# A second attention in three PSUM banks: pieces in turn with the scores, 64-byte slots, and a spreading DMA issued by ScalarE

## The edit

The bank E is given to the probabilities, which have three banks now. They are used in turns of five places a step, four for scores and one for a piece, so each piece waits for the exponential that last read its bank, and the score that follows in that bank waits for whoever reads the piece. ScalarE and VectorE take their part of a piece at the beginning of a step and no longer after its second score, and VectorE makes the slots before the gates. ScalarE waits for its copy of the turned maxima and issues the spreading DMA itself. A slot is 16 integers, 64 bytes, all with the token's number: the list is filled by one DMA of 2 MB out of memory that later holds weights, and the loads of slots are 64 bytes a partition. The store of finished rows comes later in SyncE's order. Three blocks (`moe_0`, `attention_1`, `experts_1`) end without GpSimd's drain.

```diff
-        block = ctx.enter_context(nc.Block())
+        block = ctx.enter_context(nc.Block(no_gpsimd_drain=True))
...
+SLOT = 16
-    NBANK, NPB = 3, 2
+    NBANK, NPB = 3, 3
-        spare = sb("f_spare", [P, 2, P], I32)
+        spare = m.W[:, 0:SLOTS // P * SLOT].bitcast(I32).rearrange("p (r s a) -> p r s a", r=SLOTS // P // P, a=SLOT)
-        src = sb("f_src", [P, CT], I32)
+        src = sb("f_src", [P, CT, SLOT], I32)
-        O, X, E = NBANK + NPB, NBANK + NPB + 1, NBANK + NPB + 2
+        O, X = NBANK + NPB, NBANK + NPB + 1
+        ROUND = CT * NB
+        def p_bank(s, j):
+            return NBANK + ((HG + 1) * s + j) % NPB
+        def bank_of(q):
+            return p_bank((q + 3 * CT) % ROUND, HG)
+        def turn_before(s, j):
+            at = (HG + 1) * s + j
+            for back in range(1, 2 * NPB):
+                step, place = divmod(at - back, HG + 1)
+                if p_bank(step % ROUND, place) == p_bank(s, j):
+                    return step, place
...
+                if isinstance(n, int) and n == LEAD - 1 and w == 0:
+                    sp.wait_ge(spare_out, 32)
...
-            def spread(k, g):
-                pool.wait_ge(mT_out, k + 1)
-                apart(m, pool)
-                pool.dma_start(qs[g][KS:KS + MR, :, :],
-                               mT[KS:KS + MR, :].unsqueeze(1).to_broadcast([MR, HG, S])).then_inc(mT_spread, 16)
...
                     pool.indirect_dma_start(m.slots1, bass.IndirectOffsetOnAxis(ap=dst[:, a, j:j + 1], axis=0),
-                                            src[:, j:j + 1], None).then_inc(scattered, 16)
+                                            src[:, j, :], None).then_inc(scattered, 16)
...
+            def piece_read(s, n, done):
+                if s < 0:
+                    s, n, done = s + ROUND, n - 1, done[1:] + [False]
+                for q, b in piece(s, n, done):
+                    if q in (0, 1):
+                        pe.wait_ge(aT_out, 2 * b + q + 1)
+                    elif q in (2, 3):
+                        pe.wait_ge(x_done, 2 * b + q - 1)
+                    elif q in (7, 8):
+                        pe.wait_ge(hT_out, 2 * b + q - 6)
+                    elif q == 9:
+                        pe.wait_ge(lg_done, b + 1)
+                    elif q == 14:
+                        pe.wait_ge(pos_used, 2 * b + 2)
+            def piece_bank_free(s, n, k, b, scores, done):
+                if scores:
+                    step, place = turn_before(s, HG)
+                    assert step == s
+                    pe.wait_ge(p_done, STEPS * k + HG * b + place + 1)
+                    return
...
-            def probability_scores(k, g, b, j):
+            def probability_scores(k, g, b, j, s, n, done):
...
-                at_least(pe, p_done, STEPS * k + before(NPB, g, x))
-                pe.matmul(ps[:, NBANK + turn(NPB, g, x), :], ks[g][0:KS + MR, j, b * P:(b + 1) * P], qs[g][0:KS + MR, j, :],
+                step, place = turn_before(s, j)
+                if place == HG:
+                    piece_read(step, n, done)
+                else:
+                    at_least(pe, p_done, STEPS * k + HG * (b - s + step) + place + 1)
+                pe.matmul(ps[:, p_bank(s, j), :], ks[g][0:KS + MR, j, b * P:(b + 1) * P], qs[g][0:KS + MR, j, :],
                           start=True, stop=True).then_inc(z_done, 1)
...
                     for q, batch in piece(CT * w + b, n, done):
+                        if q in PE_PIECES:
+                            back, tb = lagged(b, LAG_T)
+                            piece_bank_free(CT * w + b, n, k - back, tb, live[back], done)
...
-            def maxima_parts_out(k):
+            def maxima_parts_out(k, g):
                 act.wait_ge(mT_done, k + 1)
                 at_least(act, mT_spread, 16 * k)
                 act.activation(mT[KS:KS + MR, :], ps[KS:KS + MR, X, 0:S // 2].bitcast(BF16), ACT.Copy).then_inc(mT_out, 1)
+                act.wait_ge(mT_out, k + 1)
+                act.dma_start(qs[g][KS:KS + MR, :, :],
+                              mT[KS:KS + MR, :].unsqueeze(1).to_broadcast([MR, HG, S])).then_inc(mT_spread, 16)
...
-        idx = [sb(f"d_idx{g}", [P, 1], I32) for g in range(NBUF)]
+        idx = [sb(f"d_idx{g}", [P, SLOT], I32) for g in range(NBUF)]
```

More of the change, by code:

```diff
@@ L1448, in lagged, with turn, before @@
             return -((b - lag) // CT), (b - lag) % CT
[L1450 to L1457, removed]
+        def turn(g, x):
+            return (STEPS * g + x) % NBANK
+        def before(g, x):
+            return 0 if g == 0 and x < STEPS * NB % NBANK else x - NBANK + 1
+        ROUND = CT * NB
[9 more added lines that the diff above has]
+                    return step, place
         def piece(s, n, done):
@@ L1491, in _ @@
             sp.wait_ge(made, 1)
-            sp.dma_start(m.slots1[0:SLOTS, :].rearrange("(p r s) a -> p r (s a)", p=P, s=2 * P)[:, 0:1, :],
-                         spare[:, :, :].rearrange("p r s -> p (r s)").unsqueeze(1)).then_inc(spare_out, 16)
-            sp.dma_start(m.slots1[SLOTS:SLOTS + P, :].rearrange("s a -> a s"), spare[0:1, 0, :]).then_inc(spare_out, 16)
+            sp.dma_start(m.slots1[0:SLOTS, :].rearrange("(p s) a -> p (s a)", p=P),
+                         spare.rearrange("p r s a -> p (r s a)")).then_inc(spare_out, 16)
+            sp.dma_start(m.slots1[SLOTS:SLOTS + P, :].rearrange("(s b) a -> b s a", b=1), spare[0:1, 0]).then_inc(spare_out, 16)
             sp.wait_ge(zeroed, 1)
@@ L1525, in part @@
                     load_v((w + 1) % NB, n + (w + 1) // NB, (w + 1) % NB)
+                if w == 3 and done[2]:
+                    sp.wait_ge(row_done, n - 1)
+                    sp.dma_start(m.rows1[bass.ds((n - 2) * S, S), :].rearrange("(t p) n -> p t n", p=P), row[:, :, :])\
+                      .then_inc(row_out, 16)
                 if live[2] and not (isinstance(k, int) and k + 2 >= GROUPS):
@@ L1559, in _ @@
             pool.wait_ge(preset, 1 + PARTS)
-            pool.iota(spare[:, :, :], pattern=[[0, 2], [1, P]], base=T, channel_multiplier=0).then_inc(made, 1)
+            pool.iota(spare, pattern=[[0, SLOTS // P // P], [1, P], [0, SLOT]], base=T, channel_multiplier=0).then_inc(made, 1)
             pool.memset(zero[:, :], 0.0).then_inc(zeroed, 1)
@@ L1610, in scatter @@
                     apart(m, pool)
-                    pool.tensor_copy(src[:, :], tokid[:, bass.ds(b * CT, CT)]).then_inc(src_done, 1)
+                    pool.tensor_copy(src[:, :, :], tokid[:, bass.ds(b * CT, CT)].unsqueeze(2).to_broadcast([P, CT, SLOT]))\
+                        .then_inc(src_done, 1)
                     if isinstance(b, int) and b == 0:
@@ L1625, in part @@
                     pool.tensor_tensor(rstd[:, :], ve[:, :], m.minus_half[:, 0:CT], ALU.pow).then_inc(rstd_done, 1)
-                if live[1]:
-                    spread(k - 1, (w - 1) % NB)
                 if live[0]:
@@ L1644, in maxima_scores @@
                 x = HG * b + j
-                at_least(pe, max_done, STEPS * k + before(NBANK, g, x))
-                pe.matmul(ps[:, turn(NBANK, g, x), :], qs[g][0:KS, j, b * P:(b + 1) * P], ks[g][0:KS, j, :],
+                at_least(pe, max_done, STEPS * k + before(g, x))
+                pe.matmul(ps[:, turn(g, x), :], qs[g][0:KS, j, b * P:(b + 1) * P], ks[g][0:KS, j, :],
                           start=True, stop=True).then_inc(s_done, 1)
-            def probability_scores(k, g, b, j):
+            def piece_read(s, n, done):
[18 more added lines that the diff above has]
+                    return
+                pe.wait_ge(p_done, STEPS * GROUPS)
+                for back in range(1, NPB + 1):
+                    if p_bank((s - back) % ROUND, HG) == p_bank(s, HG):
+                        piece_read(s - back, n, done)
+            def probability_scores(k, g, b, j, s, n, done):
                 if b == 0 and j == 0:
@@ L1690, in sums_rows @@
                 last.then_inc(oT_done, 1)
+            PE_PIECES = (0, 1, 2, 3, 7, 8, 9, 14)
             def att_turned(b, h):
[L1693 to L1698, removed]
+                pe.wait_ge(att_done, NB * (b + 1))
                 for d in range(DT):
                     for j in range(HT):
-                        last = pe.transpose(ps[:, E, (HT * d + j) * P:(HT * d + j + 1) * P],
+                        last = pe.transpose(ps[:, bank_of(h), (HT * d + j) * P:(HT * d + j + 1) * P],
                                             att[:, HT * h + j, d * P:(d + 1) * P], m.ident[:, :])
@@ L1708, in projected @@
                         pe.wait_ge(w_in, 32)
-                    pe.wait_ge(aT_out, 2 * b + 2)
-                else:
-                    pe.wait_ge(x_done, 2 * b + 1)
+                pe.wait_ge(aT_out, 2 * b + h + 1)
                 for j in range(HT):
                     for d in range(DT):
-                        last = pe.matmul(ps[:, E, j * D:(j + 1) * D], attT[:, d, (HT * h + j) * P:(HT * h + j + 1) * P],
```

(82 more changed lines are left out.)

## The program it belongs to

```python
# second layer; ctx has the shape of x; 16 heads of 16 numbers; E = 8 experts, H = 704
h = _layernorm(x)
q = (h @ Wq.T + bq); k = (ctx @ Wk.T + bk); v = (ctx @ Wv.T + bv)      # split into heads
weights = jax.nn.softmax(jnp.einsum('bhnd,bhmd->bhnm', q, k) * 16 ** -0.5, axis=-1)
x = x + jnp.tanh(g_xattn[1]) * (jnp.einsum('bhnm,bhmd->bhnd', weights, v) @ Wo.T)
h = _layernorm(x)
scores = jax.nn.softmax(h @ Wg.T, axis=-1)
w, idx = jax.lax.top_k(scores, 2)
w = w / (w.sum(axis=-1, keepdims=True) + 1e-20)
y = sum over the two chosen experts of w * (silu(h @ W1[e].T) * (h @ W3[e].T)) @ W2[e].T
x = x + jnp.tanh(g_ffn[1]) * y
```

## Baseline

| | before |
|---|---|
| median of three runs | 1985.36 us (1977.7 to 1987.84) |
| profiled execution, its own time | 1968.24 us |
| its span | 1966.4 us |
| TensorE busy | 1659.2 us (84%) |
| VectorE busy | 932.2 us (47%) |
| ScalarE busy | 691.4 us (35%) |
| GpSimd busy | 514.2 us (26%) |
| TensorE busy of 80 us, 1020 to 1100 us | 75.36 us |
| VectorE, ScalarE busy in the same stretch | 61.46 us, 50.20 us |
| TensorE busy of 560 us, 1400 to 1960 us (experts) | 556.64 us |

### One profiled run, no edit

How to read it: one execution, slowest core, us unless ns; L and a number is a source line. 1 busy time by engine, 2 the same in 40 slices (tenths; PEclk the granted TensorE clock), 3 DMA queues, 4 the chain that set the end, 5 groups by cost and what they waited for, 6 DMA issues and landing times. The chain is left out here.

```text
span 1966.4 us, 28343 instructions
## 1 busy us (share of the span) xinstructions
PE 1659.2 (84%) x7445; PEld 970.7 (49%) x7446; DVE 932.2 (47%) x2261; ACT 691.4 (35%) x1411; POOL 514.2 (26%) x607
## 2 busy tenths in 40 slices
PE   7997559577639769998899899718999999999998
PEld 4665436355525422333333333315666666666665
DVE  3656778300017768777768686222223222232222
ACT  2221111133315526665556566402222222222222
POOL 0001100377740111112212221322323323233232
PEclk9998569889759969999999999958999999999999
DMA  3003230267758993458456564411112122121121
GB/s 134 32 22 155 99 97 0 66 157 164 158 127 247 314 235 78 94 133 122 117 109 130 105 127 96 127 17 25 31 29 33 30 30 32 27 33 30 30 32 25
DMA packets 166719, 179.51 MB, mean 91 GB/s; under 512 B 32257, under 2 KB 142242, under 8 KB 165634
## 3 DMA queue, kind: packets, MB, share of 16 engines
q1 hardware_dynamic: 138722, 143.69, 28.4%
q0 software_dynamic: 26944, 34.69, 10.8%
q10 hardware_dynamic: 992, 0.40, 0.1%
HBM read 113.42 MB, written 63.66 MB: 90 GB/s over the span
## 5 line engine op out<-in xcount | busy, mean ns | idle before, releaser
L1866 DVE TENSOR_REDUCE t_nm<-t_ps 128x1 f32<-128x512 f32 x512 | 322.9, 684 | 117.8 <-PE t_ps L1646 106.8
L2202 PE MATMUL d_ps<-W,d_xT 128*128 x1136 | 368.4, 467 | 1.2 <-ACT d_xT L2254 1.2
L1792 ACT ACTIVATE t_pr<-t_ps 128x512 f32<-128x512 f32 x512 | 281.5, 598 | 163.4 <-PE t_ps L1656 152.0
L2293 DVE SCALAR_TENSOR_TENSOR d_a<-d_th,d_ps 128x352 f32<-128x352 f32 x142 | 74.0, 521 | 462.5 <-ACT d_th L2263 359.0
L2202 PEld LDWEIGHTS d_ps<-W,d_xT 128*128 128x128 f32 x1136 | 205.5, 191 | 116.0 <-issue 26.2
L1656 PE MATMUL t_ps<-W 108*128 108x512 bf16 x512 | 201.6, 396 | 38.4 <-DMA W<-t_mT 25.0
L1646 PE MATMUL t_ps<-W 96*128 96x512 bf16 x512 | 206.4, 406 | 21.4 <-DMA W<-qk 18.8
L2241 PE MATMUL d_ps<-W,d_bT 128*128 (+1 forms) x852 | 213.9, 393 | 1.7 <-issue 0.8
L2156 POOL DMA_INDIRECT d_xg<-rows,d_idx x71 | 70.2, 988 | 415.1 <-DMA d_idx<-slots 365.5
L2241 PEld LDWEIGHTS d_ps<-W,d_bT 128*128 128x128 f32 (+1 forms) x852 | 150.1, 189 | 46.8 <-issue 29.4
L1665 PE MATMUL t_ps<-t_pr,t_va 128*32 128x512 f32 x1024 | 141.6, 627 | 0.0
(11 more groups left out here) (240 smaller groups left out, 2270.8 us busy)
## 6 DMA issues: line engine op xcount, KB each, us to landing
e_w<-in_w SPq DMA_DIRECT2D x128, 128.0 KB, 2.8
qk<-p_part SPq DMA_DIRECT2D x96, 128.0 KB, 3.2
W<-qk SPq DMA_DIRECT2D x64, 192.0 KB, 4.2
acc<-b_zero SPq DMA_DIRECT2D x8, 1024.0 KB, 10.7
p_acc<-acc SPq DMA_DIRECT2D x16, 512.0 KB, 5.6
v_heads<-p_v SPq DMA_DIRECT2D x8, 1024.0 KB, 5.3
W<-qk SPq DMA_DIRECT2D x64, 128.0 KB, 4.2
t_va<-v_heads SPq DMA_DIRECT2D x32, 256.0 KB, 5.2
```

The costliest lines, as they stand in the source:

```text
L1792: act.activation(pr[:, x % NPR, :], ps[:, NBANK + turn(NPB, g, x), :], ACT.Exp, scale=float(HD) ** -0.5)\
L1866: dve.tensor_reduce(nm[u][:, x:x + 1], ps[:, turn(NBANK, g, x), :], AX.X, ALU.max, negate=True)\
L2202: last = pe.matmul(ps[:, HB + 2 * half + w, 0:HH], xT[u][:, d, :], m.W[:, bass.ds(off + ((w * DT + d) * H2 + half * HH), HH)], start=(d == ...
L2293: dve.scalar_tensor_tensor(a[:, half, :], th[:, half, :], 1.0, ps[:, HB + 2 * half, 0:HH], ALU.add, ALU.mult)\
```

## Timing with the edit

The kernel now needs 3.5% less time.

The changed kernel takes 1911.93 us (median of four runs, 1910.87 to 1914.11) against 1981.53 us before, a ratio of 0.9654 with a 95% interval of 0.961 to 0.9698. The profiled execution took 1911.95 us, its span is 1910.1 us.

A forecast was written before the change was run, and what follows sets the result against it. The prediction took TensorE to set the pace in the second attention and to bind the experts. It summed 20 (spread) + 18 (bank) + 14 (tail) - 3 (issuing) = 49 us, forecasting 1936 us, between 1905 and 1965 us.

The forecast's parts named there:

- 14 us for the slots: Attention's tail: if 64-byte slots land in a few microseconds, two waits on scatters give back about 14 us.
- The spread: Second attention: TensorE's waits for spread maxima, some 30 to 40 us, fall away without the GpSimd hop; half counted, 20 us.
- ScalarE's issuing: Second attention: ScalarE issues the spread itself in 32 groups, 0.1 us felt in each, a loss of 3 us.
- slack in ScalarE: Second attention: TensorE sets the pace in steps of about 4 us, while ScalarE and VectorE have slack.
- The third bank: Second attention: a third probability bank lets TensorE run further ahead of ScalarE, a gain of 18 us.
- The fear that pieces in the banks would hold the scores: Attention: 64 pieces each hold the next score 0.7 us, 45 us, leaving about 2000 us; slower by over 0.5%: chance 0.06.
- are bound by TensorE and stay: Experts behind the attention: TensorE is their limit, so their time stays and no gain was counted.
- The drains: Drains left out: counted at nothing, since no row of the profile prices them.
- The larger filling of the list: Larger filling of the slots: runs while the queues have little else to do; no cost in the sum.

## Looking back

### Why the sum came near although its largest term was wrong

The time fell by 69.6 us where 49 us were forecast, within the range of 1905 to 1965 us. That the sum came so near is in part luck: one term of 20 us had the wrong sign, and gains that were not counted, above all in the attention and the experts, made up for it.

- **The main cause: the list's slots grew from 4 to 64 bytes.** With the 64-byte slots alone the kernel took 1918.2 us, 0.9645 of the time before (0.9611 to 0.9679), as much as the whole change (0.9654, 0.961 to 0.9698). With slots of four bytes and the rest of the change it took 1965.62 us. The prediction counted 14 us for the slots, in the tail only. They act in three places: alone they shorten the attention by 30.8 us, its tail by 14.6 us and the experts by 8.3 us. In the tail the scatters have landed 1.3 us after the last issue ended and not 15 us after it; this term was sized rightly.
- **The spread, 20 us by letting ScalarE issue it: the step that failed.** The spread is the DMA that copies the row maxima to the four heads, and TensorE's second scores wait for it. The prediction read these waits, 24 to 35 us from 780 to 1220 us and some 30 to 40 us in the whole stage, as the price of the hop to GpSimd, and counted half of them as gained. (It added waits of products and of weight loads; they overlap, and TensorE stood some 25 us in the whole attention.) All of them lay behind the first scatter. With 64-byte slots and GpSimd still issuing they are gone; with four-byte slots and ScalarE issuing, the products still stood 14.0 us. The four-byte scatters slowed other transfers: in the kernel before a load of 704 KB landed in 13.5 us (5.4 us with 64-byte slots alone), and one spread, issued at 894.09 us, was there only at 905.65 us (2.4 us in the median with 64-byte slots alone). Not every transfer suffered alike: in the changed kernel with four-byte slots the 256 KB loads of v took 8.3 us in place of 5.5 us, and the 192 KB loads of queries and keys 3.7 us in place of 3.5 us. After a stand of 4.95 us the granted clock was 1.2 GHz and no longer 2.4 GHz; over 887 to 1230 us it was 0.96 of full speed before and 0.99 with 64-byte slots alone. A wait that names a DMA says that it was late, and not whose fault it was; that the waits began with the first scatter was a sign of it.
- **ScalarE's issuing, counted at 3 us, costs about 20 us.** With GpSimd issuing, the otherwise unchanged new kernel took 1891.48 us, 20.4 us less. So the change of issuer, forecast to give 20 - 3 = 17 us, cost 20.4 us. An issue held ScalarE for 0.82 us, and issuing twice lengthened the attention by another 31.5 us; TensorE's second score products stood 1.4 us for the exponentials with GpSimd issuing, 12.2 us with one issue on ScalarE and 27.2 us with two. The prediction counted on slack in ScalarE, which was busy for 50.20 of 80 us; but the exponentials empty the banks that TensorE needs next, so that a delay of some 0.8 us at one place passes to TensorE.
- **The third bank, 18 us: about right.** With two probability banks and the old places of the pieces, gates and store of rows the kernel took 1928.84 us, 16.9 us more. This is the price of all of these together; no run has the third bank by itself. The fear that pieces in the banks would hold the scores, to about 2000 us, did not come true: from 780 to 1220 us TensorE's second score products stood 1.8 us for VectorE's reading of the projection and 4.5 us for ScalarE's copies of turned pieces, their weight loads 7.9 and 8.0 us.
- **The experts "are bound by TensorE and stay": wrong.** They became 10.9 us shorter; with slots of four bytes in the changed kernel they are 12.8 us longer again. TensorE showed busy for 556.64 of 560 us before, but the ends of its products are modelled, and the chain of waits showed scatter, slot load and gather in a ring of some 8.7 us a block, a little longer than TensorE's 8.59 us. The load of 64-byte slots lands in 1.6 us where it took 2.0 us, which brings the ring below TensorE's time: loads follow each other every 8.54 us and no longer 8.68 us, 71 x 0.145 = 10 us.
- **The drains, counted at nothing, are worth 7.1 us** (1919.05 us with them), most of it between the last scatter and the first load of slots, 8.8 against 3.5 us.
- **The larger filling of the list, counted at nothing, was not quite free.** From the first score to the first second score the changed kernel needs 22.7 us, with slots of four bytes, the only difference, 19.4 us.

The parts other than the slots nearly cancel: from the slots alone to the whole change the median went from 1918.2 to 1911.93 us, with some 17 us gained by the banks and 7 us by the drains, and 20 us lost by ScalarE's issuing. (The first of these was measured on another chip, on which the kernel before took 1989.72 us.)

The Trainium skill, page "DMA: Bandwidth & Descriptors", section "Specifications", says that transfers below 512 bytes are done by reading, modifying and writing. By that both sizes of slot would be slow; here the scatters of 64 bytes had landed 1.3 us after the last issue where those of four bytes took 15 us, so the rule does not explain the step between them. The section "Back-pressure in remote DMA" of the same page of the Trainium skill says that stalled writes also stall the other queues of their engine. It speaks of another kind of transfer; the later landing of other loads beside four-byte scatters agrees with it, but no run shows this mechanism. The section "Issuing engines are not separate DMA queues" of that page of the Trainium skill calls the time that it takes to initiate a DMA usually small relative to the DMA itself. Here it was 0.82 us in each group, beside 2.4 us until the same DMA landed when GpSimd issued it, and it decided 20 us.

What stays open is why four bytes land so slowly: whether the size of a write or the neighbourhood of 16 slots in 64 bytes does it. A scatter of four bytes to places 64 bytes apart would tell; it was not tried.

### What to carry to other kernels

When waits for a DMA begin at a certain time, look for what else began to move then before moving the DMA to another engine; tiny indirect writes can slow the transfers beside them. An engine that has slack on average can still have none where it empties the buffers of the engine that sets the pace, so try whether an idle engine can issue the DMA. A full busy share of TensorE does not prove that it is the limit: compare its time for one turn with that of the ring that the chain of waits shows.

### What the runs showed of the hardware

At the stage's end, five scatters of 128 writes of four bytes had landed 15 us after the last of them was issued, of 64 bytes 1.3 us after it (2.1 us at least from the start of an issue, 3.8 us in the median, over all 64 scatters of the kernel with 64-byte slots alone). With four bytes the DMA engines were busy for 0.62 of the time from 900 to 1200 us while moving 120 GB/s, with 64 bytes 0.51 and 128 GB/s. Loading 128 slots of 64 bytes was faster than loading 128 of four, 1.6 against 2.0 us. Issuing the same spreading DMA held ScalarE for 0.82 us and GpSimd for 0.64 us. After TensorE had stood for 4.95 us its granted clock was 0.50 (1.2 GHz) from 906 to 908 us, and 1.00 (2.4 GHz) from 910 to 912 us, when it worked again.
